# Moving the third attention's keys, giving last turns rows of their own, and reordering routing in a four-layer gated transformer kernel

## What was changed

- The keys, values and value pairs of the third attention (`K`) are made in stretch one, among the last steps, and no longer in stretch two. GpSimd makes the fourth attention's first two key spreads ahead of the list.
- In each loop's last turn every tile has a result place of its own in PSUM, in SBUF and in the row numbers, is multiplied and scattered by itself, and waits for no earlier store; other turns wait for the store itself, not for GpSimd's word on it.
- The row numbers are taken by one copy, and the minimum is applied later.
- The table of tiles is made in fewer operations, and its starts are released before its experts.
- In stretch two the two choices are added up, and the gates made, before the positions (`T` before `R`).
- The first four tiles of rows of each loop are read by two queues (SyncE and ScalarE), two each.
- The last batch of `x` is added and stored in halves.
- Both lists are new; filler steps are in stretch one as well (six steps, 16 products), and in stretch two one step of 9 products stands for ten steps of 28.

```diff
-    ... L13 L23 R11 R02 L33 R21 R03 R12 R13 R22 R23
+    ... L02 L12 L21 K0 L31 Z33 L22 L03 K1 R01 L32 L13 C30 K2 L23 R02 R11 L33 R21 R03 R12 C00 R13 K3 R22 R23
-    K0 K1 K2 K3 D00 D01 D10 D02 F0 Q00 D11 Q10 D12 H00 H10 ... R2 T2 J13 L03 L13 R3 T3
+    D00 D01 D10 D02 F0 Q00 Q10 D11 D12 H00 H10 ... T2 R2 J13 L03 L13 T3 R3
...
     def tile_table(self, tiles):
-        c.link(dve.tensor_tensor(n_f, w.run[0:1, :], w.small8[0:1, R_BASE, :], ALU.subtract))
-        c.link(dve.tensor_scalar(n_f, n_f, float(P - 1), None, ALU.add))
-        c.link(dve.tensor_copy(w.tiles_i[:, :], n_f))
+        c.link(dve.tensor_tensor(w.tiles_i[:, :], w.run[0:1, :], w.tile_base[:, :], ALU.subtract))
         c.link(dve.tensor_scalar(w.tiles_i[:, :], w.tiles_i[:, :], P.bit_length() - 1, None, ALU.arith_shift_right))
-        c.link(dve.tensor_copy(ends, w.tiles_i[:, :]))
+        c.link(dve.tensor_copy(n_f, w.tiles_i[:, :]))
+        c.mark(dve.tensor_scalar(skip, n_f, -1.0, float(TILES_E), ALU.mult, ALU.add))
...
-        c.link(dve.tensor_tensor(past, no, end, ALU.is_ge))
-        c.mark(dve.tensor_reduce(expert, past, AX.X, ALU.add))
-        c.link(dve.tensor_tensor(starts, past, end, ALU.mult))
-        c.link(dve.tensor_reduce(start, starts, AX.X, ALU.max))
-        c.link(dve.tensor_tensor(start, w.tile_no[:, 0:tiles], start, ALU.subtract))
-        c.link(dve.scalar_tensor_tensor(start, expert, float(TILES_E), start, ALU.mult, ALU.add))
-        c.mark(dve.tensor_copy(w.table[:, 0, 0:tiles], expert))
-        c.link(dve.tensor_copy(w.table[:, 1, 0:tiles], start))
-        dve.sem_inc(s.table_ready, 1)
+        c.link(dve.tensor_tensor(past, bcast(no, 2, last), bcast(a[:, 0:last], 1, tiles), ALU.is_ge))
+        c.link(dve.tensor_tensor(skipped, past, bcast(skip[:, 0:last], 1, tiles), ALU.mult))
+        c.link(dve.tensor_reduce(extra, skipped, AX.X, ALU.add))
+        dve.tensor_tensor(w.table[:, 1, 0:tiles], no, extra, ALU.add).then_inc(s.table_ready, 1)
+        c.link(dve.tensor_reduce(expert, past, AX.X, ALU.add))
+        c.link(dve.tensor_copy(w.table[:, 0, 0:tiles], expert))
...
+def load_first(eng, w, s, rows, half, table_ready, scattered):
+
+    eng.wait_ge(table_ready, 1)
+    tiles = tile_starts(eng, w, half * HALF, HALF)
+    for sem, n in scattered:
+        eng.wait_ge(sem, n)
+    for j, tile in enumerate(tiles):
+        load_tile(eng, w, s, rows, tile, half * HALF + j)
...
-    pool.sem_inc(s.y_free, 2)
     with pool.Fori(0, turns - 1) as it:
         for half in range(2):
-            scatter(it, half, (2 * half, 2 * half + 1))
-        for half in range(2):
-            pool.wait_ge(s.y_stored[half], (it + 1) * (16 * HALF))
-            pool.sem_inc(s.y_free, 1)
-    scatter(turns - 1, 0, (0, 1))
-    scatter(turns - 1, 1, (2,))
+            scatter(it, half, half, (2 * half, 2 * half + 1))
+    for j in range(UNROLL - 1):
+        scatter(turns - 1, j // HALF, j, (j,), 1)
...
-    def outputs(it, half, last):
-        own = slice(half * HALF, last + 1)
+    def outputs(it, half, first, last, stored=False, place=0):
+        own = slice(first, last + 1)
         dve.wait_ge(s.y_full, it * UNROLL + last + 1)
-        dve.wait_ge(s.y_free, 2 * it + 1 + half)
-        dve.tensor_tensor(w.tile_y[:, own], tile4(w.py[:, half, :])[:, 0:last + 1 - half * HALF],
+        if stored:
+            dve.wait_ge(s.y_stored[half], it * (16 * HALF))
+        src = w.last_y[first] if place else w.py[:, half, 0:HALF * P]
+        dve.tensor_tensor(w.tile_y[:, place, own], src.rearrange("p (t d) -> p t d", d=P),
                           bcast(w.dest_f[:, 1, 1, own], 2, P), ALU.mult).then_inc(s.y_out, 1)
-        dve.tensor_copy(w.dest[:, own], w.dest_f[:, 1, 0, own]).then_inc(s.dest_ready, 1)
+        dve.tensor_tensor(w.dest[:, place, own], w.dest_f[:, 1, 0, own], dump[:, place, own], ALU.min).then_inc(s.dest_ready, 1)
```

More of the change, by code:

```diff
@@ L238, in allocate @@
     w.dest_f = sb("dest_f", [P, 2, 2, UNROLL])
-    w.dest = sb("dest", [P, UNROLL], U32)
+    w.dest = sb("dest", [P, 2, UNROLL], U32)
     w.pos_f = sb("pos_f", [P, 2, NT])
@@ L276, in allocate @@
     w.tiles_i = sb("tiles_i", [1, NE], I32)
+    w.tile_base = sb("tile_base", [1, NE])
     w.table = sb("table", [1, 2, TILES_3 + AHEAD * UNROLL], I32)
@@ L433, in loop_sems @@
     s.y_stored = [sem("y_stored0"), sem("y_stored1")]
-    s.y_free = sem("y_free")
     return s
@@ L585, in experts2, with pairs @@
         mm.then_inc(s.td_full, 1)
-    def pairs(self, k, values, ready=None):
-        pe, w, s = self.pe, self.w, self.s
+    def pairs(self, k, values, s, ready=None):
+        pe, w = self.pe, self.w
         if ready is not None:
@@ L761, in pair_values, with take_pairs @@
         ins.then_inc(ready, 1)
-    def take_pairs(self, k):
-        self.dve.wait_ge(self.s.sel_full, k + 1)
-        self.pair_values(self.w.V0[:, k], self.w.pa[:, 0:1, :], CUT1, self.w.pm1, self.s.vals_ready)
+    def take_pairs(self, k, s):
+        self.dve.wait_ge(s.sel_full, k + 1)
+        self.pair_values(self.w.V0[:, k], self.w.pa[:, 0:1, :], CUT1, self.w.pm1, s.vals_ready)
     def positions(self, k):
@@ L787, in tile_table @@
         dve, w, s, c = self.dve, self.w, self.s, self.c
-        n_f, ends, ends2 = w.tiles8[:, 0, :], w.tiles8[:, 1, :], w.tiles8[:, 2, :]
-        c.link(dve.tensor_tensor(n_f, w.run[0:1, :], w.small8[0:1, R_BASE, :], ALU.subtract))
-        c.link(dve.tensor_scalar(n_f, n_f, float(P - 1), None, ALU.add))
-        c.link(dve.tensor_copy(w.tiles_i[:, :], n_f))
+        n_f, ends, ends2, skip = (w.tiles8[:, i, :] for i in range(4))
+        c.link(dve.tensor_tensor(w.tiles_i[:, :], w.run[0:1, :], w.tile_base[:, :], ALU.subtract))
         c.link(dve.tensor_scalar(w.tiles_i[:, :], w.tiles_i[:, :], P.bit_length() - 1, None, ALU.arith_shift_right))
-        c.link(dve.tensor_copy(ends, w.tiles_i[:, :]))
-        a, b = ends, ends2
+        c.link(dve.tensor_copy(n_f, w.tiles_i[:, :]))
+        c.mark(dve.tensor_scalar(skip, n_f, -1.0, float(TILES_E), ALU.mult, ALU.add))
+        a, b, other = n_f, ends, ends2
         for step in (1, 2, 4):
@@ L799, in tile_table @@
             c.link(dve.tensor_tensor(b[:, step:], a[:, step:], a[:, 0:NE - step], ALU.add))
-            a, b = b, a
+            a, b, other = b, other, b
         last = NE - 1
-        no = bcast(w.tile_no[:, 0:tiles], 2, last)
-        end = bcast(a[:, 0:last], 1, tiles)
+        no = w.tile_no[:, 0:tiles]
         free = w.V1[0:1].rearrange("o k g i d -> o (k g i d)")
-        past, starts = (free[:, i * tiles * last:(i + 1) * tiles * last].rearrange("o (n e) -> o n e", e=last) for i in range(2))
-        expert, start = (free[:, (2 * last + i) * tiles:(2 * last + i + 1) * tiles] for i in range(2))
-        c.link(dve.tensor_tensor(past, no, end, ALU.is_ge))
-        c.mark(dve.tensor_reduce(expert, past, AX.X, ALU.add))
-        c.link(dve.tensor_tensor(starts, past, end, ALU.mult))
-        c.link(dve.tensor_reduce(start, starts, AX.X, ALU.max))
-        c.link(dve.tensor_tensor(start, w.tile_no[:, 0:tiles], start, ALU.subtract))
-        c.link(dve.scalar_tensor_tensor(start, expert, float(TILES_E), start, ALU.mult, ALU.add))
-        c.mark(dve.tensor_copy(w.table[:, 0, 0:tiles], expert))
-        c.link(dve.tensor_copy(w.table[:, 1, 0:tiles], start))
-        dve.sem_inc(s.table_ready, 1)
+        past, skipped = (free[:, i * tiles * last:(i + 1) * tiles * last].rearrange("o (n e) -> o n e", e=last) for i in range(2))
+        extra, expert = (free[:, (2 * last + i) * tiles:(2 * last + i + 1) * tiles] for i in range(2))
+        c.link(dve.tensor_tensor(past, bcast(no, 2, last), bcast(a[:, 0:last], 1, tiles), ALU.is_ge))
[4 more added lines that the diff above has]
+        c.link(dve.tensor_copy(w.table[:, 0, 0:tiles], expert))
     def take_outputs(self, k):
@@ L823, in take_outputs @@
         c.link(dve.tensor_tensor(w.x[:, k], w.x[:, k], tile4(w.prob[:, k, :]), ALU.add))
+PARTS = [(k, 0, NT) for k in range(NB - 1)] + [(NB - 1, 0, NT // 2), (NB - 1, NT // 2, NT)]
 def add_outputs(dve, w):
-    for k in range(NB):
+    for i, (k, a, b) in enumerate(PARTS):
         dve.wait_ge(w.outputs_loaded[k], 16 * 3)
-        dve.tensor_tensor(w.x[:, k], w.x[:, k], tile4(w.prob[:, 2 * k, :]), ALU.add).then_inc(w.first_added, 1)
-        dve.wait_ge(w.first_added, k + 1)
-        dve.tensor_tensor(w.x[:, k], w.x[:, k], tile4(w.prob[:, 2 * k + 1, :]), ALU.add).then_inc(w.result, 1)
+        dve.tensor_tensor(w.x[:, k, a:b], w.x[:, k, a:b], tile4(w.prob[:, 2 * k, :])[:, a:b], ALU.add).then_inc(w.first_added, 1)
+        dve.wait_ge(w.first_added, i + 1)
+        dve.tensor_tensor(w.x[:, k, a:b], w.x[:, k, a:b], tile4(w.prob[:, 2 * k + 1, :])[:, a:b], ALU.add).then_inc(w.result, 1)
 class Act:
@@ L937, in run, with a_tensor @@
             steps[name[0]](k, *[int(piece) for piece in name[1:]])
-def a_tensor(nc, pe, w, s, q):
+def a_tensor(nc, pe, w, s, q, sc):
     def keys0(k, piece):
@@ L1107, in rows1, with keys2 @@
```

(103 more changed lines are left out.)

36 lines of the change are left out of this document (19 added, 17 removed), and 22 rows, old and new, of tables (ORDER_A, ORDER_C).

## What the kernel has to compute

```python
x = x + tanh(g_xattn[0]) * attention_16_heads_masked(layernorm(x), ctx)
x = x + tanh(g_ffn[0])   * soft_mixture_of_8_linears(layernorm(x))
x = x + tanh(g_xattn[1]) * two_key_attention_16_heads(layernorm(x), ctx)   # with layernorms inside
x = x + tanh(g_ffn[1])   * top1_of_8_experts(layernorm(x))    # 128 -> 512 -> 128, gelu, routed
x = x + tanh(g_xattn[2]) * top32_of_77_attention(layernorm(x), ctx)
x = x + tanh(g_ffn[2])   * linear_by_position(layernorm(x))   # 8 linears
x = x + tanh(g_xattn[3]) * attention_16_heads(ctx, ctx, layernorm(x))
x = x + tanh(g_ffn[3])   * top2_of_8_experts(layernorm(x))    # 128 -> 344 -> 128, silu-gated, routed
```

## Baseline

| what | value |
|---|---|
| time, median of three | 833.24 us |
| profiled execution, its own time / its span | 833.44 us / 831.5 us |
| PE busy | 656.8 us (79%), 3714 products |
| DVE busy | 579.5 us (70%) |
| ACT busy | 291.5 us (35%) |
| POOL busy | 213.7 us (26%) |
| chain that ended last | PE 44%, DVE 37%, issue 6%, DMA 4% |
| mean granted TensorE clock | 0.88 of full speed |

### One profiled run, no edit

One profiled execution on the slowest core, in us unless ns is written; L12 is line 12 of the kernel. 1 busy time (PEld: TensorE's weight loads), 2 busy tenths in 40 slices (PEclk: granted clock), 3 DMA queues, 4 the chain that ended last, 5 costly groups with the idle time before them and its releaser, 6 DMA issues.

```text
span 831.5 us, 12376 instructions
## 1 busy us (share of the span) xinstructions
PE 656.8 (79%) x3714; PEld 434.7 (52%) x3714; DVE 579.5 (70%) x1820; ACT 291.5 (35%) x672; POOL 213.7 (26%) x224
## 2 busy tenths in 40 slices
PE   3898878789778898757788865899898972399991
PEld 2555453454343443335688443676775641399990
DVE  4839687957897778786454469389869676277773
ACT  3051321335325265422474343224231421134430
POOL 4121000321030230124144510121201255234441
PEclk9999999999979989975799556999999975599996
DMA  8999997000000000000121100000005000111225
GB/s 274 278 211 176 192 208 110 0 1 1 0 2 0 26 14 0 1 0 30 40 73 39 60 0 1 0 2 1 1 1 212 21 31 32 48 51 51 57 55 164
DMA packets 67992, 51.24 MB, mean 62 GB/s; under 512 B 4960, under 2 KB 65308, under 8 KB 67689
## 3 DMA queue, kind: packets, MB, share of 16 engines
q1 hardware_dynamic: 62313, 42.35, 24.2%
q0 software_dynamic: 3520, 7.27, 2.7%
q10 hardware_dynamic: 2112, 1.05, 0.4%
HBM read 21.04 MB, written 29.61 MB: 61 GB/s over the span
## 4 chain that ended last, share of the span: by engine, by line
PE 44%; DVE 37%; issue 6%; DMA 4%; ACT 3%; SPq 2%; POOL 2%; DVEq 2%; POOLq 0%; ACTq 0%
PE pa L533 5%; PE pa L1047 5%; PE pa L1930 5%; DVE x L701 5%; PE py L548 5%; PE td L583 4%; DVE shifted L741 4%; DVE g L739 4%; PE pa L516 3%; DVE bn_st L637 3%; PE py L1941 3%; PE td L491 2%; DVE nmax L1377 2%; PE py L1058 2%; POOL rows L918 2%
## 5 line engine op out<-in xcount | busy, mean ns | idle before, releaser
L903 POOL TENSOR_TENSOR rstd_x<-var,mhalf 128x4 f32<-128x4 f32 x32 | 33.3, 1040 | 282.3 <-DVE var L644 282.3
L1769 POOL DMA_INDIRECT outputs<-qT,dest x62 | 62.4, 1006 | 102.9 <-DVE dest L1861 92.5
L1930 PE MATMUL pa<-xnT,shifted 128*128 128x128 f32 x652 | 82.3, 281 | 1.5 <-ACT xnT L1890 1.5
L1047 PE MATMUL pa<-qT,K 128*128 128x512 f32 (+1 forms) x160 | 76.8, 620 | 6.5 <-ACT prob L1172 3.5
L1930 PEld LDWEIGHTS pa<-xnT,shifted 128*128 128x128 f32 x652 | 78.7, 198 | 2.3 <-issue 1.2
L860 ACT ACTIVATE xn_rows<-x,shift_x,rstd_x 128x128 f32<-128x128 f32 x128 | 52.6, 484 | 66.8 <-POOL shift_x L905 66.8
L1172 ACT ACTIVATE prob<-pa,nmax 128x512 f32<-128x512 f32 (+1 forms) x80 | 54.3, 685 | 43.3 <-DVE nmax L1377 42.6
L739 DVE TENSOR_REDUCE g<-pa 128x8 f32<-128x616 f32 x64 | 50.8, 794 | 15.3 <-PE pa L516 14.4
L877 ACT ACTIVATE prob<-pa 128x512 f32<-128x512 f32 (+1 forms) x96 | 48.9, 609 | 34.3 <-PE pa L533 34.3
L1377 DVE TENSOR_REDUCE nmax<-pa 128x1 f32<-128x512 f32 (+1 forms) x80 | 52.3, 686 | 10.2 <-PE pa L1047 10.1
L1941 PE MATMUL py<-shifted,prob 128*128 128x128 f32 x418 | 56.3, 279 | 3.5 <-DVE prob L1852 2.7
(11 more groups left out here) (236 smaller groups left out, 1226.5 us busy)
## 6 DMA issues: line engine op xcount, KB each, us to landing
rows<-no_row SPq DMA_DIRECT2D x2, 10400.0 KB, 96.0
big<-in_big SPq DMA_DIRECT2D x1, 4288.0 KB, 13.7
qT<-rows SPq DMA_DIRECT2D x64, 65.0 KB, 1.9
big<-in_big SPq DMA_DIRECT2D x1, 4112.0 KB, 14.9
prob<-outputs SPq DMA_DIRECT2D x8, 256.0 KB, 4.4
x<-in_x SPq DMA_DIRECT2D x4, 256.0 KB, 6.5
W<-in_W SPq DMA_DIRECT2D x2, 512.0 KB, 3.5
prob<-outputs ACTq DMA_DIRECT2D x4, 256.0 KB, 5.7
```

Of the source, the lines that this page charges most:

```text
L1047: pe.matmul(w.pa[0:n, g, :], w.K1[:, k % 2, g].rearrange("p c h j -> p (c h j)")[:, c:c + n], w.qT[:, k], start=True, stop=True).then_inc( ...
L1769: pool.indirect_dma_start(w.outputs[:, :], bass.IndirectOffsetOnAxis(ap=w.dest[:, j:j + 1], axis=0), w.tile_y[:, j, :], None).then_inc(s.y ...
L1930: mm = pe.matmul(w.pa[:, bank, i * P:(i + 1) * P], first[:, j, (half * nc + i) * P:(half * nc + i + 1) * P], w.tile_rowsT[:, j * P:(j + 1) ...
```

## Expected

The prediction saw a serial chain between the kernel's parts, not one full engine. About 19.5 us removed, less 3 to 5 us paid back for keys and fillers, net about 16 us: 817 us, range 806 to 828.

## Measured

New time over old: 0.9861, so faster.

The kernel after the change takes 819.25 us (median of four runs, 818.02 to 823.01) beside 831.81 us before (828.46 to 833.84): ratio 0.9861, 95% interval 0.9825 to 0.9896, so 1.4% faster, about 11.6 us (12.6 us by the two medians; where two runs are set beside each other below, the ratios times 832 us are meant unless the medians are named). The prediction was 817 us with a range of 806 to 828. The profiled execution after took 823.01 us itself, the slowest of the four, so its trace shows 10.4 us of gain (span 831.5 to 821.1 us).

A forecast was written before the change was run, and what follows sets the result against it.

The forecast's parts named there:

- the keys "partly in gaps", for 3 to 5 us: End of stretch one: four key batches of about 2.6 us TensorE and 1 us VectorE, plus fillers, cost 3 to 5 us.
- that the keys' leaving is part of what stretch two's start gains: Start of stretch two: with keys gone nothing precedes the first addition, put at 462; queries some 6.5 us earlier.
- the other reason: Joint after loop one: rows of their own for the last turn let stores start some 3 us earlier.
- 3 us from the shorter table and two queues in stretch one: Stretch one: first rows land 4.5 us after the table; two queues and six fewer small operations give about 3 us.
- the 1 us forecast: End of stretch two: reading the first rows by two queues gives 1 us.
- the gates before the table, 6 us: End of stretch two: gates first on VectorE start the last eight scatters near 698.5, not 704.78, 6 us off the path.
- the end: End of the kernel: separate stores of the last tiles and the halved last output give about 2 us.
- the shorter row-number step: Loop one: the shorter row-number step gives 1 us.
- The strongest way named for a slower kernel: Stretch one: keys and sixteen fillers, 17 us of TensorE, wholly on the path: 838 us; slower by over 0.5% 0.05.

## Afterwards

### Why the prediction was right in direction and size, and where its sum was wrong

**The outcome and its main cause.** The change made the kernel about 11.6 us faster (ratio 0.9861). That is a gain of about 20 us and a loss of about 8. With only the third attention's keys put back to the head of stretch two the kernel took 812.1 us (ratio 0.9761, 19.9 us faster than before), so all the rest of the change gives 20 us, and making the keys in stretch one costs 8.3 us of it. By the traces before and after, stretch one ended 3.5 us later; loop one, from scatter to scatter, was 2.9 us shorter (62.6 to 59.7), the joint behind it, from that scatter to stretch two's first query product, 4.4 us shorter (17.8 to 13.4), stretch two 5.8 us (237.2 to 231.5), and all that follows 0.8 us. Of this the price of the keys and the place of the gates were tried by runs of their own; the shorter loop and joint are read from the waits in the traces. Some 2 to 3 us at the end of stretch one, gained with its old list, have no cause that a run shows.

**What it got nearly right, in part by luck.** The forecast was 817 us: 19.5 us removed, 3 to 5 us paid back. The part removed was 19.9 us as measured without the keys' move. But its terms did not come out one by one: the tables and the end gave less than forecast, and an earlier end of stretch one that was not forecast made up for it. The point that moved the total is the price of the keys.

**Failed step: the keys "partly in gaps", for 3 to 5 us.** The forecast let the keys' work at the end of stretch one fall partly into idle time. It cost 8.3 us by the times (some 5 to 12 by the two intervals) and 8.0 us by the traces at the last scatter of stretch one. On the chain that ended last in the kernel after, the keys' products stand with about 9 us of TensorE's time (2.5, 2.6, 1.4 and 2.6 us for the four batches), nearly all of their work. The last scatter of stretch one started at 391.48 us without the keys, at 399.47 with them at the end of the stretch, and at 399.55 with them some 50 us earlier, where TensorE's clock was at its full 2.4 GHz. So they are not cheap where the clock is high either: with them there, the attention's last addition was 6.4 us later (374.65 against 368.30 us). Neither place had a gap for the keys' work, up to 10 us of TensorE at the lower clock and 4 us of VectorE.

**Failed step: that the keys' leaving is part of what stretch two's start gains.** The forecast put this joint's gain at 6.5 us and named the keys as one of two reasons. From loop one's last product to the first query product it took 23.5 us before (452.9 to 476.39), 15.4 after, and 15.9 us with the keys still there. So the keys' leaving is worth 0.5 us there, and the 8 us come from the other reason and what follows from it. GpSimd no longer waits for earlier stores before the last turn's scatters (3.69 us idle before, 0.31 after), so the loads are issued 4.4 us behind the last product instead of 8.0 (457.15 to 461.50; 452.9 to 460.90). In the kernel after, the addition comes 2.9 us behind the loads' issue instead of 5.7. With the keys still there it comes 3.5 us behind it: begun at once behind the loop, at a granted clock of 1.00 where it had been 0.50, the keys are done when the load lands. The last 1.6 us lie between the addition and the query product (8.2 instead of 9.8 us), where 7.2 us of TensorE for spreading the gates of the layer's feed-forward had stood before; in the kernel after that work is done by the time the loads are issued, in 4.5 us (457.08 to 461.55). The keys hide behind scatters and loads that must land anyway. On this the Trainium skill, TensorE: Matmul & The Clock Gate, section "What's actually happening", says that the throttled clock is the default and that activity lifts it; the traces here agree, with 1.00 from 448.3 to 456.0 us, where the keys follow the loop without a break in the kernel with the keys back, and 0.50 behind 2.5 us of idleness in the kernel before. How much of this is due to the result places of their own is open: with VectorE awaiting the stores again in the last turn, the kernel took 823.65 us (ratio 0.9889), but its trace showed the loop's last scatter moved by no more than 0.4 us.

**Failed step: 3 us from the shorter table and two queues in stretch one.** The first load waits for the table's reads and for the last scatter's landing, whichever is later. In the kernel before, the reads ended last, but by only about 0.3 us: the load was issued 2.75 us after the last scatter's start (395.99 to 398.74), and where the scatter alone released it, 2.5 us (399.47 to 401.98 in the kernel after, with the table ready at 398.42). So a shorter table and fewer reads per queue could give no more than about 0.3 us. From the first load's issue to the first product on the rows it took 3.7 us before (398.74 to 402.42) and about 3.2 us with two queues and the keys put back (393.96 to 397.13), so the queues gave some 0.5 us there; in the kernel after even that was hidden, as the first product waited for the last addition to `x`, behind the keys of the last batch. At the end of stretch two the queues gave 0.6 us of the 1 us forecast (716.15 to 719.81; 706.58 to 709.63). The forecast also had the first rows land 4.5 us after the table; that is where the last of four loads is issued (400.36 us), and it landed at 402.3 us. The Trainium skill, DMA: Bandwidth & Descriptors, section "Anatomy of one DMA — SWDGE (gpsimd) path", puts some 2 us on a GpSimd-issued transfer, most of it until the landing is confirmed; on the total the traces agree, with 2.3 us from the issue of such a scatter of rows to its landing.

**Held in direction, missed as a step of its own: the gates before the table, 6 us.** With the table back in front of the gates the kernel took 825.3 us (ratio 0.9914), 4.4 us more by the ratios, and GpSimd's wait before the last eight scatters was 6.61 us instead of 0.99. But the step is not 6 us by itself, as the forecast had it: alone, in the kernel before, it gave 1.5 us (831.05 beside 832.48, ratio 0.9982, 0.9965 to 0.9999), since the eight scatters of the batch before, 1.26 us each, filled GpSimd up to 701.3 us. The trace before showed that limit: GpSimd was idle for only 3.58 us ahead of the last eight. In the kernel after, those earlier scatters start 7 us sooner (684.17 against 691.33 us); ten filler products of 4.45 us stood ahead of that batch's ranks and are gone from the new list, but how much of the room they made was not tried.

**Missed in size: the end.** The forecast was 2 us from separate stores of the last tiles and a halved last output. The last scatter came 1.4 us nearer to the start of the last products (3.57 to 2.16 us), but the time from the last loads' issue to the third batch's addition grew from 7.3 to 8.4 us (818.63 to 825.97; 807.47 to 815.86), and from that issue to the end of the span it took 13.6 us instead of 12.9. Why is open. The forecast's 1 us for the shorter row-number step was not tried by itself.

The strongest way named for a slower kernel, keys and fillers lying wholly on the path for 17 us, did not come true, but half of it did: the keys lay on it with 8 us. The fillers with the new list showed no cost (with the keys back, 812.1 us with both and 813.9 us without).

### What to carry to other kernels

Work that has no input from the step before is best placed behind a transfer that must land anyway; moved into a stretch where two engines hand the chain to each other, it cost most of its time at both places tried here. When a table and a scatter both release a load, look which ends last before shortening one, and by how much: here it was 0.3 us. An engine that issues a queue of scatters should not itself wait for their landing if only another engine's buffer needs it; and a reordering on one engine pays only as far as the queue it feeds stood idle, and the trace before shows that idle time.

### What the runs showed of the hardware

- The same four batches of keys took 10.5 us behind 2.5 us of idle TensorE (453.0 to 455.5 us; clock 0.50 from there on) and 7.7 us behind an unbroken loop (clock 1.00).
- An indirect scatter of 128 rows takes GpSimd 0.96 us and a gap of 0.30 us, back to back: eight of them 10 us. That queue set how early the last eight could start with only the gates moved, and the end of stretch one with the keys put back (twelve scatters from 377.08 us on).
- Two queues instead of one for the first four tiles of rows took 0.5 to 0.6 us off the time from the first load's issue to the first product that needs the rows (3.7 to 3.2 or 3.1 us).
- Identical code of stretch two differed by 4.2 us between two traces (227.5 and 231.7 us).
